# Four chained transformer layers on one core: staging layer 0's expert weights and splitting the opening loads

### What does this kernel compute?

```python
x = x + _L0_xattn_ref(_layernorm(x), ctx_768, ...)   # cosine similarity of rows and context
x = x + _L0_ffn_ref(_layernorm(x), ...)              # 8 experts of 336, all computed, gated
x = x + _L1_xattn_ref(...);  x = x + _L1_ffn_ref(...)  # attention; top 2 of 8 experts
x = x + _L2_xattn_ref(...);  x = x + _L2_ffn_ref(...)
x = x + _L3_xattn_ref(...);  x = x + _L3_ffn_ref(...)
```

```python
for e in range(E):
    g = jnp.einsum('bsh,ih->bsi', hidden_states, gate_w[e])
    u = jnp.einsum('bsh,ih->bsi', hidden_states, up_w[e])
    y = jnp.einsum('bsi,hi->bsh', jax.nn.silu(g) * u, down_w[e])
    out = out + scores[..., e:e + 1] * y
```

### What does the change do?

- Layer 0's gate and up weights get buffers in chunk order, `[P, TRIP, P]`. They are loaded as they lie in memory into the unused end of `w_tile` (`wg_in`, `wu_in`), right behind group 0's x, the constants and the context, and GpSimd copies them from there into chunk order: ten copies (`lay_out`), five for each tensor, at three places of group 0's `layer0`. TensorE reads contiguous weights, and waits for the copies that a chunk needs.
- ScalarE issues four loads (`wv0`, `bv0`, `wt0`, `bt0`); with the constants they are `first_loaded`. Router and actor weights are in `up_loaded` with the staged weights, the down weights in `down_loaded`, the weights of the later attention behind x of groups 1 to 7 in `rest_loaded`.
- The waits for all weights at each engine's start are gone. VectorE begins when x of group 0 is there; each semaphore is awaited at the step that needs it. The scaling of the query biases moves to layer 1's first use.

```diff
+LAID = [(0, 4), (4, 8), (8, 12), (12, 16), (16, TRIP)]
+AFTER = {6: [0, 1], 11: [2, 3], 17: [4]}
...
-        wg = sb("wg0", [P, CHUNKS[0], ROWS[0]])
-        wu = sb("wu0", [P, CHUNKS[0], ROWS[0]])
-
-        wg_by, wu_by = (w[:, :, :].rearrange("p c r -> p (c r)").rearrange("p (r c) -> p c r", c=TRIP) for w in (wg, wu))
+        wg = sb("wg0", [P, TRIP, P])
+        wu = sb("wu0", [P, TRIP, P])
...
+        wg_in, wu_in = (front[:, WFRONT * WIDTH[2] - k * TRIP * P:WFRONT * WIDTH[2] - (k - 1) * TRIP * P] for k in (2, 1))
...
-                for which, w, ready in ((0, wg_by, g_ready), (1, wu_by, u_ready)):
+                for k, (c0, _) in enumerate(LAID):
+                    if n == c0:
+                        pe.wait_ge(up_laid, 2 * (k + 1))
+                for which, w, ready in ((0, wg, g_ready), (1, wu, u_ready)):
...
-            dve.memset(ctxT2[C:C + 1, :, :], 1.0).then_inc(started, 1)
-            dve.wait_ge(started, 2)
-            dve.wait_ge(w_loaded, W0_DMAS)
+            dve.memset(ctxT2[C:C + 1, :, :], 1.0).then_inc(consts, 1)
             dve.wait_ge(x_loaded, 16)
-            dve.wait_ge(consts, 4)
-            dve.tensor_copy(next_row[:, :], list_start)
+            dve.wait_ge(consts, 5)
...
-            pool.wait_ge(consts, 4)
-            pool.wait_ge(w_loaded, W0_DMAS)
-            pool.wait_ge(x_loaded, 16)
+            pool.wait_ge(consts, 5)
+            pool.wait_ge(first_loaded, FIRST_DMAS)
...
+            def lay_out(k):
+
+                c0, c1 = LAID[k]
+                if k == 0:
+                    pool.wait_ge(up_loaded, UP_DMAS)
+                for to, rows in ((wg, wg_in), (wu, wu_in)):
+                    pool.tensor_copy(to[:, c0:c1, :], rows.rearrange("p (r c) -> p c r", c=TRIP)[:, c0:c1, :])\
+                        .then_inc(up_laid, 1)
+
...
+                if g == 0 and s in AFTER:
+                    for k in AFTER[s]:
+                        lay_out(k)
```

More of the change, by code:

```diff
@@ L52 @@
 SHARE = P // EXPERTS
[L53 removed]
+REST, DOWN = 16 * (1 + 7 + 2), 16 * (SHARE + 2)
 LAG = 2
@@ L363, in build @@
         XT = Y[:, P:2 * P]
-        started = semaphore("started")
-        w_loaded = semaphore("w_loaded")
+        first_loaded = semaphore("first_loaded")
+        scaled = semaphore("scaled")
         shared_loaded = semaphore("shared_loaded")
@@ L372, in build @@
         rest_loaded = semaphore("rest_loaded")
+        up_loaded = semaphore("up_loaded")
+        down_loaded = semaphore("down_loaded")
+        up_laid = semaphore("up_laid")
         consts = semaphore("consts")
@@ L584, in _ @@
             sp.dma_start(x[:, 0, :, :], d["x"][0].rearrange("t p d -> p t d")).then_inc(x_loaded, 16)
-            sp.dma_start(const[:, :], d["const"]).then_inc(w_loaded, 16)
+            sp.dma_start(const[:, :], d["const"]).then_inc(first_loaded, 16)
             sp.dma_start(ctxT2[0:C, 0, :], d["ctxT"][0]).then_inc(ctx_loaded, 16)
[L587 to L597, removed]
+            sp.dma_start(wg_in, d["wg0"].rearrange("p c r -> p (c r)")).then_inc(up_loaded, 16)
+            sp.dma_start(wu_in, d["wu0"].rearrange("p c r -> p (c r)")).then_inc(up_loaded, 16)
+            routing = [(wr[:, :, :], "wr"), (aw1[:, :], "aw1"), (ab1[:, :], "ab1"), (aw2[:, :], "aw2")]
+            for dst, name in routing:
+                sp.dma_start(dst, d[name]).then_inc(up_loaded, 16)
+            sp.dma_start(ab2[:, :], d["ab2"].partition_broadcast(P)).then_inc(up_loaded, 16)
             for j in range(SHARE):
@@ L602, in _ @@
                 down = d["wd0"].rearrange("r (e c) o -> c e r o", e=EXPERTS)
-                sp.dma_start(wd[j::SHARE, 0:some, :], down[c, :, row:row + some, :]).then_inc(rest_loaded, 16)
+                sp.dma_start(wd[j::SHARE, 0:some, :], down[c, :, row:row + some, :]).then_inc(down_loaded, 16)
                 if some < TRIP:
-                    sp.dma_start(wd[j::SHARE, some:TRIP, :], down[c + 1, :, 0:TRIP - some, :]).then_inc(rest_loaded, 16)
+                    sp.dma_start(wd[j::SHARE, some:TRIP, :], down[c + 1, :, 0:TRIP - some, :]).then_inc(down_loaded, 16)
             sp.dma_start(x[:, 1:GROUPS, :, :], d["x"][1:GROUPS].rearrange("g t p d -> p g t d")).then_inc(rest_loaded, 16)
-            sp.wait_ge(consts, 4)
+            attention = [(bq[:, :], "bq"), (wq[:, :, :], "wq"), (wk[0:C, :, :], "wk"), (wk[C:C + 1, :, :], "bk"),
+                         (wv[0:C, :, :], "wv"), (wv[C:C + 1, :, :], "bv"), (wo[:, :, :], "wo")]
+            for dst, name in attention:
+                sp.dma_start(dst, d[name]).then_inc(rest_loaded, 16)
+            for dst, name in ((bo[:, :, :], "bo"), (br3[:, :], "br3")):
+                sp.dma_start(dst, d[name].partition_broadcast(P)).then_inc(rest_loaded, 16)
+            sp.wait_ge(consts, 5)
             def load_context(g):
@@ L1185, in _, with scale_queries @@
         def _(act):
[L1186 to L1191, removed]
+            first = [(wv0[:, :], "wv0"), (bv0[:, :], "bv0"), (wt0[0:C, :], "wt0"), (wt0[C:C + 1, :], "bt0")]
+            for dst, name in first:
+                act.dma_start(dst, d[name]).then_inc(first_loaded, 16)
+            def scale_queries():
+                for K in (1, 2, 3):
+                    scale = float(P) ** -0.5 if K == 1 else float(HD) ** -0.5
+                    ins = act.activation(bqs[:, K - 1:K], bq[:, K - 1:K], ACT.Copy, scale=scale)
+                ins.then_inc(scaled, 1)
             def evacuate_norm(K, g, w):
@@ L1209, in read_queries1 @@
                 act.wait_ge(proj[1].sem, proj[1].at(1, g, 1))
+                if g == 0:
+                    scale_queries()
+                    act.wait_ge(scaled, 1)
                 act.activation(qT[:, 1, :], D[:, :], ACT.Identity, bias=bqs[:, 0:1], scale=float(P) ** -0.5)\
@@ L1270, in layer0 @@
                 if s == 15:
+                    if g == 0:
+                        act.wait_ge(up_loaded, UP_DMAS)
                     act.wait_ge(act1_psum.sem, act1_psum.at(0, g, 1))
@@ L1623, in layer0 @@
                     normalize(0, g, LN1)
+                if g == 0 and s == 3:
+                    dve.wait_ge(first_loaded, FIRST_DMAS)
+                    dve.tensor_copy(next_row[:, :], list_start)
+                if g == 0 and s == 21:
+                    dve.wait_ge(up_loaded, UP_DMAS)
                 if s == 6:
```

17 lines of the change are left out of this document (11 added, 6 removed).

### Where does the old version spend its time?

One profiled execution on the slowest core, in us unless ns is written; L12 is line 12 of the kernel. 1 busy time (PEld: TensorE's weight loads), 2 busy tenths in 40 slices (PEclk: granted clock), 3 DMA queues, 4 the chain that ended last, 5 costly groups with the idle time before them and its releaser, 6 DMA issues. The chain is left out here.

```text
span 2011.2 us, 35857 instructions
## 1 busy us (share of the span) xinstructions
PE 1768.9 (88%) x10982; PEld 1372.5 (68%) x10982; DVE 1304.1 (65%) x3574; ACT 920.3 (46%) x3205; POOL 780.1 (39%) x803
## 2 busy tenths in 40 slices
PE   3899999999999998889898999899998998887874
PEld 1577677776777788766575887678777775564663
DVE  1567776777867643256676777678767686675643
ACT  1222222222222222287765566556565567776621
POOL 1445556565655621323242222322214224343444
PEclk9899999999989999899898999889999999997977
DMA  5605122520601088842015661276333535552766
GB/s 157 224 5 171 51 74 68 190 109 8 146 20 59 31 310 261 298 146 85 27 27 188 199 201 47 63 256 219 99 145 102 164 113 147 143 164 67 198 181 200
DMA packets 171307, 269.70 MB, mean 134 GB/s; under 512 B 24364, under 2 KB 103662, under 8 KB 170862
## 3 DMA queue, kind: packets, MB, share of 16 engines
q1 hardware_dynamic: 148894, 237.69, 37.2%
q0 software_dynamic: 12288, 25.19, 4.1%
q10 hardware_dynamic: 9936, 4.53, 0.8%
HBM read 202.44 MB, written 82.91 MB: 142 GB/s over the span
## 5 line engine op out<-in xcount | busy, mean ns | idle before, releaser
L1901 POOL DMA_INDIRECT list<-xn,pos x192 | 191.3, 997 | 323.1 <-DVE pos L1595 192.3
L1971 POOL TENSOR_TENSOR hid<-tg,uc 128x512 f32<-128x512 f32 x168 | 217.9, 1297 | 230.3 <-DVE tg L1684 229.2
L1255 ACT ACTIVATE probT<-B 128x512 f32<-128x512 f32 x256 | 158.6, 620 | 212.9 <-PE B L880 212.4
L1303 ACT ACTIVATE tg<-up 128x512 f32<-128x512 f32 x168 | 100.3, 597 | 299.1 <-PE up L994 286.4
L1003 PEld LDWEIGHTS Y<-wd,hid 128*128 128x128 f32 x1344 | 180.2, 196 | 72.9 <-issue 45.1
L1249 ACT ACTIVATE prob<-up,nmax 128x128 f32<-128x128 f32 x588 | 209.8, 392 | 2.9 <-DVE nmax L1446 2.9
L1681 DVE TENSOR_TENSOR uc<-up,ytmp 128x512 f32<-128x512 f32 x168 | 114.9, 684 | 143.2 <-PE up L994 125.2
L994 PE MATMUL up<-x2T,wg 128*128 128x512 f32 x336 | 200.8, 680 | 2.7 <-DVE tg L1684 2.7
L1788 DVE COPY xsT<-Y 128x128 f32<-128x128 f32 x262 | 75.1, 287 | 188.7 <-PE Y L1036 188.4
L1003 PE MATMUL Y<-wd,hid 128*128 128x128 f32 x1344 | 181.2, 279 | 5.7 <-DVE x L1689 5.6
L994 PE MATMUL up<-x2T,wu 128*128 128x512 f32 x336 | 180.1, 619 | 0.0
(11 more groups left out here) (243 smaller groups left out, 3960.6 us busy)
## 6 DMA issues: line engine op xcount, KB each, us to landing
w_tile<-wt SPq DMA_DIRECT2D x46, 768.0 KB, 4.7
list<-w_tile SPq DMA_DIRECT2D x21, 1536.0 KB, 14.3
w_tile<-wt SPq DMA_DIRECT2D x45, 512.0 KB, 5.3
w_tile<-wt SPq DMA_DIRECT2D x55, 321.0 KB, 3.5
wg<-list SPq DMA_DIRECT2D x262, 64.0 KB
wd<-wt SPq DMA_DIRECT2D x20, 768.0 KB
list<-wu SPq DMA_DIRECT2D x193, 64.0 KB
wd<-wt SPq DMA_DIRECT2D x16, 512.0 KB
```

Source lines behind the costliest of these rows:

```text
L1255: act.activation(probT[:, (2 * r + i) % 4, :, :], B4[:, :, :], ACT.Copy).then_inc(probT_done.sem, 1)
L1901: pool.indirect_dma_start(out=list_to(K, g)[:, :], in_=xn2[:, t, :], in_offset=None, out_offset=bass.IndirectOffsetOnAxis(ap=pos[:, g, s, ...
L1971: pool.tensor_tensor(hid[:, n % HRING, :], tg[:, n % 2, :], uc[:, n % 2, :], ALU.mult)\
```

### How long did it take before?

| | |
|---|---|
| runs | 2001.98, 2015.2, 2015.51 us, median 2015.2 |
| profiled execution | 2013.27 us, span from first to last instruction 2011.2 us |
| mean granted clock of TensorE | 0.942 of 2.4 GHz |
| busy share of the span | PE 88%, PEld 68%, DVE 65%, ACT 46%, POOL 39% |
| first group of layer 0 starts its chunks | about 64 us; layer 0 ends about 720 us |

### What was predicted before the run?

The opening was taken as bound by one chain of waiting engines, layer 0 by TensorE. Opening 13.9 - 0.3 - 2.0 - 2.3 = 9.3 us plus layout 9.6 gave 18.9, so 2013.27 - 18.9 = 1994 us; range 1979 to 2008.

### Faster or slower?

Change in run time: -0.92%.

The changed kernel takes 1994.67 us, the median of five runs (1988.33 to 1997.83), against 2014.23 us for the kernel before (five runs, 2001.98 to 2015.51). The ratio is 0.9908, with a 95% interval of 0.9883 to 0.9934 (a ratio given here is not the quotient of the two medians): faster by 0.9%.

| profiled execution | before | after | gain, us | forecast |
|---|---|---|---|---|
| time, us | 2013.27 | 1994.67 | 18.6 | 18.9 |
| group 1's first statistics, us | 60.07 | 54.52 | 5.55 | 9.3 |
| layer 0, from the first expert product on VectorE, us | 700.15 | 687.61 | 12.54 | 9.6 |
| the rest (difference of the rows above), us | | | 0.5 | 0 |

The account below looks back on a forecast made before the run.

Parts of the forecast that it names:

- What bounds the kernel: Whole kernel: the opening is one chain of waiting engines, layer 0 is paced by TensorE; the change can act in both.
- The earlier start: Opening: VectorE's first statistics wait only for x and move from 18.51 to about 4.6 us, 13.9 us earlier.
- the loads in doubt: Opening: ScalarE's four loads, staged up and gate weights, and attention weights might land late; no wait counted, at most 2 us.
- The copies: Opening: ten GpSimd copies of 1.04 us, 1.30 for the two longer, cost 0.3, 2.0 and 2.3 us, leaving 9.3.
- second normalization L1434: Opening, beside copies 5 to 8: 2.0 us lost, chosen between 0.95 (one copy awaited) and 4.2 (four).
- actor's second product L1984: Opening: copies 9 and 10 ahead of it add 2.1 us, and 0.2 for a held VectorE operation, 2.3 in all.
- the rival in which the copies hold its chain: Opening: at 2.6 us a copy it loses 1.1 us, total 2005; chance 0.17, to the point of slower 0.05.
- The rival's own sums: Opening: delays for copies of c us: 4c - 6.4 at the variance, 4c at the normalization, 2.5c - 0.5 at the actor.
- The layout in layer 0: TensorE's up products: contiguous weights save 0.12 us a chunk, 17.3 us in all, of which 9.6 reach the end.
- The third reading: Layer 0: wg passes busy 200.8 us against 180.1 for wu, 20.7 / 168 = 0.123 a chunk, taken as the stride's price.
- part is given back: Layer 0: TensorE's four waits for VectorE per group swallow savings in 8 of 18 paying chunks; 10 of 18 are kept.
- The rival by which the layout gives nothing: Layer 0: the layout brings nothing at the end, only the opening's 9.3 us is left, 2004 us; chance 0.15.

Follow-up runs that it names:

- opening_only: The changed kernel's opening loads and waits, but weights loaded straight into place with their 84-byte step, no staging or GpSimd copies; 1999.09 us, ratio 0.9937.
- layout_only: The kernel before, with gate and up weights already in chunk order in memory; old opening, no copies; 1995.74 us, ratio 0.9913.
- floor: The kernel of opening_only with the weights of layout_only: chunk order in memory, no staging, no copies; 1980.27 us, ratio 0.9827.
- six: The changed kernel with copies 9 and 10 moved from the actor to directly behind copies 5 to 8; 1986.1 us, ratio 0.9877.
- contig_copy: The changed kernel with staged weights already in chunk order in memory, so the ten copies read without a step; 1987.47 us, ratio 0.986.
- step7: The kernel of opening_only with weights interleaved by seven chunks in place of 21, 28 bytes apart; 2000.83 us, ratio 0.9925.
- step3: The kernel of opening_only with weights interleaved by three chunks in place of 21, 12 bytes apart; 1997.45 us, ratio 0.9915.

### Why the prediction came out, step by step

**What bounds the kernel.** Right. The opening's chain and TensorE's work in layer 0 are two places that add up: by the medians opening_only is 15.8 us below the kernel before, layout_only 19.2, together 35.0, and floor, which has both, 34.1.

**The earlier start.** Right: 4.88 where 4.6 was forecast. None of the loads in doubt was late: ScalarE's four, the staged weights and the attention weights cost nothing that the timeline shows.

**The copies.** The term that failed, though the total came out. Held against floor, where the same rows stand without copies:

| step | forecast, us | measured | from |
|---|---|---|---|
| earlier start | 13.9 | 13.6 | 60.07 - 46.45 |
| addition L1453 | -0.3 | -0.8 | end at 27.87 against 27.07 |
| second normalization L1434 | -2.0 | -3.9 | 5.02 against 1.11 |
| actor's second product L1984 | -2.3 | -2.9 | start at 46.83 against 39.25, less the 4.7 above |
| actor's logits L942 | 0 | -0.5 | end at 51.44 against 43.38, less the 7.6 above |
| sum | 9.3 | 5.5 | |

The clock in the stretch of the logits, after the change (stretch, length, busy us of TensorE, its weight loads, VectorE, ScalarE and GpSimd, then the granted clock and the transfers):

```profile
42.80:49.60 6.80, 2.99 (x7) 0.99 (x7) 3.96 (x2) 0.63 (x1) 4.92 (x4) 1.00 0.00 0
49.60:66.60 17.00, 10.32 (x23) 5.11 (x24) 7.38 (x28) 5.03 (x9) 3.76 (x4) 0.50 0.09 28
```

The step that failed is the choice of 2.0 us between 0.95 ("if VectorE waits for one copy") and 4.2 ("if each of its four operations waits for one"). The upper end was the mechanism, as six shows, and no reason had been given for a value between. So the opening went by the rival in which the copies hold its chain, at a lower price than that rival's 2.6 us a copy. The rival's own sums differ at this place: about 5 us in one, 4c = 10.4 in the other; with c = 1.29 its 4c and 2.5c - 0.5 give 5.2 and 2.7 us, against 3.9 and 2.9 measured. The premise, that an operation with its operands in SBUF waits for GpSimd, held for L1453, L1434 and L1663; L1445 and L1449, with an operand in a PSUM bank, did not wait. The copy's length was too small as well, 1.04 taken where 1.29 is right: the price of the step of 84 bytes had been left to the upper bound. The estimate of 1.24 us from the Trainium skill (GPSIMD Engine Reference, Performance pitfalls for Q7 kernels) was nearer. By the same page such a step makes an element half as dear again; here the copy takes 2.1 times as long (1.29 against 0.61). The last row is clock: TensorE stood idle 3.81 us ahead of the logits, they began at 49.60, where the granted clock falls to its lower level, and took 1.84 us against 1.05 in floor. With 5.02 us at the normalization the forecast's own condition for being wrong ("if L1415 behind copy 5 takes over 4 us") was met for this term.

**The layout in layer 0.** The 0.12 us a chunk were right: 17.3 us forecast, 16.9 measured. The third reading behind it was not: the wg passes were to be as busy as the wu passes and still are 6.1 us busier (183.9 against 177.8), so by that reading 14.6 of the 20.7 us were the layout. That part is given back was right in the total, 7.7 us forecast and 6.2 measured, but not in its parts: the wait for w_tile, whose stretch was to swallow three of the eight chunks, grew by 0.2 us over the layer, the wait for xn, with two, by 2.9. Why is open. The net, 9.6, compares with 8.8 from the six contiguous kernels. The measured 12.5 us of this pair hold 3 us more, half of the 6.0 us less at the lower level. The rival by which the layout gives nothing falls with layout_only. So does the rule of the Trainium skill beside it, that a load's time hangs on the columns (TensorE: Matmul & The Clock Gate, LDWEIGHTS): four steps give four durations for the same 128 columns.

**The sum.** The opening was 3.8 us too good and layer 0 2.9 us too small; the first miss is an error of the working, the second, by the estimate above, mostly the clock, which the prediction had named as an uncertainty of its own. That the sum came to within a microsecond is luck in that measure.

### What carries over to other kernels?

A copy on GpSimd costs by where it stands. Put it where VectorE has no operation that reads SBUF alone: in this case each of those lasted as long as one copy, so four short ones beside four copies paid four times, while the two that read a PSUM bank were not held. Before staging data to mend a layout, see whether it can lie in that order in memory (floor), and count a strided read twice, once for TensorE's loads behind short products and once for the engine that mends it.

### What did the runs show of the hardware beyond that?

- **One operation can be passed over.** L1663, a single operation, lasted 3.28 us beside copies 9 and 10: it got in after the second copy. In contig_copy the same operation got in after the first (0.91 us). What decides is open.
- **The upper clock level comes earlier in some openings.** With the same work ahead of them the 16 products of L813 or L814 ran at 1.92 us in opening_only and step7, whose clock rows show the upper level from 14.8 and 14.2 us, and at 3.54 in the changed kernel, floor, step3 and the others. It is worth 1.6 to 1.8 us of the opening and is not the change's. Ahead of its first clock row (39 us and later in those others) a trace counts the clock as full, although 3.54 us is the time at the lower level.
- **The strided kernels spend more of layer 0 at the lower level.** It is 58.1 to 67.6 us in the profiles of the four kernels whose weights lie apart (before, opening_only, step3, step7) and 36.6 to 54.0 in the six with contiguous ones. The mean granted clock of whole runs points the same way, 0.937 to 0.939 in 59 runs against 0.942 to 0.945 in 36, but is no clean measure: the rows of opening_only and step7 hold 20.5 us at the lower level in the opening, a stretch that the other traces count as full. From 65 us on the profiled runs have 0.938 to 0.941 against 0.942 to 0.945. Why TensorE is at the lower level less often with shorter weight loads was not settled: no run held the work fixed and changed the clock alone.
